# Expert weights cast to bf16 in DRAM during an earlier stage, then loaded on SyncE's queue

## The edit

The f32 weights of experts 1 to 7 are cast to bf16 by 42 DMAs from DRAM to DRAM (six pieces per expert, the same pieces as before) on GpSimd's queue, one after every second of the 88 units, from unit 2 to unit 84. In the last stage SyncE waits for all casts and loads the bf16 pieces on its own queue, those of expert e (from 2 on) once the matmuls of expert e-2 are over. Expert 0 is still loaded from f32 on GpSimd's queue. The pair loads of the shared expert keep their places among the units.

```diff
@@ -35,7 +35,8 @@
 FBLK = ((0, 512), (512, 512), (1024, 384))
 MT = NT
 NEAR = 5
-WPIECES = ((0, 1), (2, 3), (4,), (5,))
+WPIECES = 6
+CASTS = [(e, j) for e in range(1, E) for j in range(WPIECES)]
 NG = NHEAD // 4
 KEYS = [(qb, g, kc) for qb in range(NTG) for g in range(NG) for kc in range(NT)]
 NKEY = len(KEYS)
...
@@ -90,6 +92,9 @@
     sw_down_h = nc.dram_tensor("sw_down", [2816, D], F32, kind="ExternalInput")
     out_h = nc.dram_tensor("out", [T, D], F32, kind="ExternalOutput")
     xn_d = nc.dram_tensor("xn_d", [T, D], BF16, kind="Internal")
+    wg_d = nc.dram_tensor("wg_d", [E, D, 1408], BF16, kind="Internal")
+    wu_d = nc.dram_tensor("wu_d", [E, D, 1408], BF16, kind="Internal")
+    wdn_d = nc.dram_tensor("wdn_d", [E, 1408, D], BF16, kind="Internal")
 
     def sb(name, shape, dtype, stack, side=None):
         if side is None:
@@ -306,14 +311,21 @@
 
     def weight_piece(e, j):
         b = e % 2
-        if j < 4:
-            dst, src = (weg[b], w_gate_h) if j < 2 else (weu[b], w_up_h)
-            c0 = (j % 2) * 4
-            return (dst.ap()[:, c0 * 1408:(c0 + 4) * 1408].rearrange("p (c f) -> p c f", c=4),
-                    src[e, c0 * 128:(c0 + 4) * 128, :].rearrange("(c p) f -> p c f", p=128))
-        f0, f1 = (0, 6) if j == 4 else (6, NFM)
-        return (wed[b].ap()[:, f0 * D:f1 * D].rearrange("p (c f) -> p c f", c=f1 - f0),
-                w_down_h[e, f0 * 128:f1 * 128, :].rearrange("(c p) f -> p c f", p=128))
+        kind, dst, src = weight_rows(e, j, (w_gate_h, w_up_h, w_down_h) if e == 0
+                                     else (wg_d, wu_d, wdn_d))
+        c0, c1 = dst
+        to = (weg, weu, wed)[kind][b]
+        w = D if kind == 2 else 1408
+        return (to.ap()[:, c0 * w:c1 * w].rearrange("p (c f) -> p c f", c=c1 - c0),
+                src.rearrange("(c p) f -> p c f", p=128))
+
+    def weight_rows(e, j, tensors):
+        kind = j // 2
+        c0, c1 = ((0, 4), (4, 8), (0, 4), (4, 8), (0, 6), (6, NFM))[j]
+        return kind, (c0, c1), tensors[kind][e, c0 * 128:c1 * 128, :]
+
+    def weights_there(e):
+        return ("_first", 32) if e == 0 else (str(e % 2), 32 * ((e + 1) // 2))
 
     def wd_chunk(f):
         return (wd_a, f * D) if f < WDA else (wd_b, (f - WDA) * D)
@@ -541,10 +553,10 @@
             b = e % 2
             k0 = e * MT
 
-            def tile(t, e=e, k0=k0, b=b):
+            def tile(t, e=e, k0=k0, b=b, there=weights_there(e)):
                 k = k0 + t
                 if t == 0:
-                    te.wait_ge(S[f"dwg{b}"], 32 * (e // 2 + 1))
+                    te.wait_ge(S["dwg" + there[0]], there[1])
                     te.wait_ge(S["a_x0"], e + 1)
                     xT = xgT0[b]
                 else:
...
@@ -1251,18 +1263,27 @@
                 load_pair(0)
             elif i == 9:
                 load_pair(1)
-        for p in range(2, NFS // 2):
-            g.wait_ge(S["t_xu"], 8 * (p - 1))
-            load_pair(p)
-            if p == 5:
+        def cast_piece(n):
+            e, j = CASTS[n]
+            kind, _, src = weight_rows(e, j, (w_gate_h, w_up_h, w_down_h))
+            _, _, dst = weight_rows(e, j, (wg_d, wu_d, wdn_d))
+            g.dma_start(dst, src).then_inc(S["d_cast"], 16)
+
+        for n in range(len(CASTS)):
+            m = 2 * n + 2
+            g.wait_ge(S["t_xu"], m)
+            if m % 8 == 0 and m // 8 + 1 < NFS // 2:
+                load_pair(m // 8 + 1)
+            if m == 32:
                 g.wait_ge(S["t_ls"], E)
                 load_down(wd_a[:, :], 0, WDA)
+            cast_piece(n)
         g.wait_ge(S["t_xu"], NUNIT)
         load_down(wd_b[:, 0:7 * D], WDA, WDA + 7)
         load_down(wd_b[:, 7 * D:14 * D], WDA + 7, NFS)
         def load_piece(e, j):
             dst, src = weight_piece(e, j)
-            g.dma_start(dst, src).then_inc(S[f"dw{'gguudd'[2 * (j // 2)]}{e % 2}"], 16)
+            g.dma_start(dst, src).then_inc(S[f"dw{'gud'[j // 2]}_first"], 16)
 
         def gather(dst, e, t, done):
             g.indirect_dma_start(dst[:, :], None, xn_d[:, :],
@@ -1292,12 +1313,7 @@
         for e in range(E):
             k0 = e * MT
 
-            def load_next(t, e=e):
-                if e + 1 < E:
-                    for j in WPIECES[t]:
-                        load_piece(e + 1, j)
-
-            def tile(t, e=e, k0=k0, load_next=load_next):
+            def tile(t, e=e, k0=k0):
                 k = k0 + t
                 if t == 0 and e + 2 < E:
                     g.wait_ge(S["t_x0"], e + 1)
@@ -1308,10 +1324,6 @@
                 if 1 <= t and t + 2 < MT:
                     g.wait_ge(S["t_x1"], 15 * e + (t if t >= 3 else 0))
                     gather(xgr[t % 2], e, t + 2, f"d_gr{t % 2}_{e}")
-                if t == 0 and e >= 1:
-                    g.wait_ge(S["t_y"], 2 * k0)
-                if t < len(WPIECES):
-                    load_next(t)
                 g.wait_ge(S["a_y"], k + 1)
                 g.wait_ge(S["v_y"], k + 1)
                 if t >= 1:
@@ -1320,9 +1332,7 @@
                     out_h[:, :], bass.IndirectOffsetOnAxis(ap=slot_col(tok_idx, e, t), axis=0),
                     y_sb[k % 2][:, :], None, compute_op=ALU.add).then_inc(S[f"d_sc_{e}"], 16)
 
-            def rest(n, e=e, k0=k0, load_next=load_next):
-                for t in range(n, len(WPIECES)):
-                    load_next(t)
+            def rest(n, e=e, k0=k0):
                 if n <= 2 and e + 1 < E:
                     g.wait_ge(S["t_x1"], 15 * (e + 1))
                     for t in range(n, 3):
@@ -1363,6 +1373,13 @@
                          ).then_inc(S["doa"] if b == 0 else S["dob"], 16)
         sy.wait_ge(S["doa"], 16 * (NT // 2))
         sy.wait_ge(S["dob"], 16 * (NT // 2))
+        sy.wait_ge(S["d_cast"], 16 * len(CASTS))
+        for e in range(1, E):
+            if e >= 2:
+                sy.wait_ge(S["t_y"], 2 * MT * (e - 1))
+            for j in range(WPIECES):
+                dst, src = weight_piece(e, j)
+                sy.dma_start(dst, src).then_inc(S[f"dw{'gud'[j // 2]}{e % 2}"], 16)
 
     with ExitStack() as st_sem:
         S = {nm: st_sem.enter_context(nc.semaphore(nm)) for nm in SEM_NAMES}
```

More of the change, by code:

```diff
@@ L75 @@
     "v_g", "v_gt", "v_y", "d_g00", "d_g01", "d_g1", "d_g2", "g_scd",
+    "dwg_first", "dwu_first", "dwd_first", "d_cast",
     "dwg0", "dwg1", "dwu0", "dwu1", "dwd0", "dwd1",
@@ L566, in gate_up @@
                     if t == 0 and blk == 0:
-                        te.wait_ge(S[f"dwu{b}"], 32 * (e // 2 + 1))
+                        te.wait_ge(S["dwu" + there[0]], there[1])
                     for c in range(NC8):
@@ L607, in tile @@
                 if t == 0:
-                    te.wait_ge(S[f"dwd{b}"], 32 * (e // 2 + 1))
+                    te.wait_ge(S["dwd" + there[0]], there[1])
                 down(0, 4)
```

## What the kernel has to compute

```python
xn = layernorm(x)                                   # x: (8, 2048, 1024), one batch entry per core
x  = x + attention(xn) + moe(xn)

# attention: 16 heads of 64, each projection through 32 harmonics (rank 32)
# moe: 8 experts, top 2, F = 1408, D = 1024, all weights f32
logits = xn @ gate_w.T
topk_w, topk_i = top_k(softmax(logits), 2)          # normalised, times 2.5
combine[t, topk_i] = topk_w
g = silu(xn @ w_gate[e]) * (xn @ w_up[e])
y = sum_e combine[:, e] * (g @ w_down[e])
y = y + swiglu_mlp(xn, sw_gate, sw_up, sw_down)     # shared expert, F = 2816
```

## Baseline

| | |
|---|---|
| time, median of 3 runs (range) | 1626.98 us (1624.0 to 1627.77) |
| profiled execution: time, span of the slowest core (6) | 1621.85 us, 1619.9 us |
| spans of the 8 cores | 1594.4 to 1619.9 us |
| busy: PE, ACT, DVE, POOL | 90%, 51%, 31%, 13% |
| DMA queue of GpSimd (q0, software_dynamic) | 63728 packets, 119.81 MB, 45.6% of 16 engines' span |
| DMA queue of SyncE (q1, hardware_dynamic) | 9216 packets, 29.36 MB, 5.8% |
| HBM | 205.29 MB read, 31.98 MB written |
| scatters `out<-y_sb` of core 6 | 37 (one per tile of 128 tokens) |
| weight pieces: `weg`, `weu`, `wed` (two sizes), median issue to landing | 17.2, 30.1, 28.1 and 18.3 us |
| loads of the shared expert's pairs: `ws_g`, `ws_u`, 512 KB each | 6.2 and 8.0 us |

### Profiler output for the unedited kernel

The page is one execution under the profiler, slowest core; times in us unless marked ns, Lnnn a source line. Parts: engine busy times, 40 slices in busy tenths (PEclk is TensorE's granted clock), DMA queues, the critical chain, the costliest instruction groups (busy, mean ns, idle before and its releaser), DMA issues.

```text
span 1619.9 us, 26172 instructions; the slowest of 8 cores (1594.4 to 1619.9 us)
## 1 busy us (share of the span) xinstructions
PE 1457.5 (90%) x9179; PEld 617.6 (38%) x9347; DVE 496.1 (31%) x871; ACT 828.2 (51%) x924; POOL 212.7 (13%) x189
## 2 busy tenths in 40 slices
PE   2657999999999999999899999999989988899895
PEld 2432333333333333333234444455445444445443
DVE  6644555533333333333311112222222212122221
ACT  3655888788989889888700002323222322223231
POOL 2430000000000000000000001222323222212111
PEclk9766999999999999999789999999999999999998
DMA  5630022023122102200499437979898999898932
GB/s 170 148 87 1 1 27 28 1 27 48 32 27 27 19 9 27 27 1 2 82 174 227 139 113 132 169 116 184 136 183 136 193 152 177 146 184 135 187 52 43
DMA packets 73225, 152.60 MB, mean 94 GB/s; under 512 B 3648, under 2 KB 26176, under 8 KB 72960
## 3 DMA queue, kind: packets, MB, share of 16 engines
q0 software_dynamic: 63728, 119.81, 45.6%
q1 hardware_dynamic: 9216, 29.36, 5.8%
q10 hardware_dynamic: 144, 1.61, 0.3%
HBM read 205.29 MB, written 31.98 MB: 146 GB/s over the span
## 4 chain that ended last, share of the span: by engine, by line
PE 70%; DMA 17%; issue 5%; DVE 3%; ACT 2%; POOL 1%; DVEq 0%; ACTq 0%; POOLq 0%; PEldq 0%; SPq 0%
PE p_f L480 19%; DMA out<-y_sb,tok_idx 10%; PE p_s L429 10%; PE p_o L516 9%; PE p_pv L443 8%; PE p_y L586 7%; PE p_g L560 6%; PE p_u L569 6%; DMA wed<-w_down 3%; DMA xgr<-xn_d,tok_idx 3%; PE p_xt L533 1%; PE p_q L362 1%; DMA x_tm<-x 1%; ACT p_sb L1156 1%; DMA xn_d<-xnh_tm 1%
## 5 line engine op out<-in xcount | busy, mean ns | idle before, releaser
L1156 ACT ACTIVATE p_sb<-p_s,bias 128x1024 bf16<-128x1024 f32 x512 | 539.3, 1115 | 62.4 <-PE p_s L429 59.5
L586 PE MATMUL p_y<-wed,gT 128*128 128x512 bf16 x777 | 192.9, 389 | 19.2 <-DMA wed<-w_down 16.9
L560 PE MATMUL p_g<-weg,xgT 128*128 128x512 bf16 (+1 forms) x874 | 194.7, 363 | 14.4 <-PEq L632 8.5
L429 PE MATMUL p_s<-qp,resk 32*128 32x512 bf16 x1024 | 202.3, 392 | 5.5 <-ACT p_sb L1156 4.4
L569 PE MATMUL p_u<-weu,xgT 128*128 128x512 bf16 (+1 forms) x875 | 192.7, 361 | 0.5
L480 PE MATMUL p_f<-xnh_fm,ws_g 128*128 128x512 bf16 x664 | 171.6, 385 | 9.9 <-issue 5.4
L480 PE MATMUL p_f<-xnh_fm,ws_u 128*128 128x512 bf16 x660 | 169.3, 383 | 7.2 <-issue 7.2
L1063 DVE SCALAR_TENSOR_TENSOR g_tm<-silu,list_w,p_u 128x512 bf16<-128x512 bf16 (+1 forms) x111 | 78.0, 703 | 288.7 <-PE p_u L569 143.4
L1194 ACT ACTIVATE xgT<-p_xt 128x1024 bf16<-128x1024 bf16 x37 | 37.9, 1023 | 220.4 <-PE p_xt L533 220.4
L1188 ACT ACTIVATE silu<-p_g 128x512 bf16<-128x512 f32 (+1 forms) x111 | 62.3, 561 | 156.7 <-PE p_g L560 156.2
L429 PEld LDWEIGHTS p_s<-qp,resk 32*128 32x128 bf16 x1024 | 48.8, 91 | 227.5 <-issue 227.5
(11 more groups left out here) (200 smaller groups left out, 1144.6 us busy)
## 6 DMA issues: line engine op xcount, KB each, us to landing
weg<-w_gate POOLq DMA_DIRECT2D x16, 1408.0 KB, 17.2
weu<-w_up POOLq DMA_DIRECT2D x16, 1408.0 KB, 30.1
wed<-w_down POOLq DMA_DIRECT2D x8, 1536.0 KB, 28.1
wed<-w_down POOLq DMA_DIRECT2D x8, 1280.0 KB, 18.3
x_tm<-x SPq DMA_DIRECT2D x16, 512.0 KB, 5.8
x<-x SPq DMA_DIRECT2D x16, 512.0 KB, 5.3
out<-o SPq DMA_DIRECT2D x16, 512.0 KB, 5.9
ws_g<-sw_gate POOLq DMA_DIRECT2D x11, 512.0 KB, 6.2
```

The source lines that it names most:

```text
L429: mm = te.matmul(p_s[pr][:, j * 512:(j + 1) * 512], resk4[r0:r0 + 32, kc * 128:(kc + 1) * 128], qp[r0:r0 + 32, g * T + qb * 512:g * T + qb ...
L560: mm = te.matmul(p_g[n % 2][:, 0:fn], xT[:, c * 128:(c + 1) * 128], weg[b][:, c * 1408 + f0:c * 1408 + f0 + fn], start=(c == 0), stop=(c = ...
L586: mm = te.matmul(p_y[half][:, :], gT[k % 2][:, f * 128:(f + 1) * 128], wed[b][:, f * D + half * 512:f * D + half * 512 + 512], start=(f == ...
L1156: s.activation(p_sb[k % 4][:], p_s[k % 2][:, :], AF.Exp, scale=0.125, bias=bias128[:]).then_inc(S["a_exp"], 1)
```

## On the chip

The edit saved 1.1% of the run time.

The time after the change is 1608.81 us (median of 4 runs, 1602.01 to 1611.78) against 1627.27 us before (4 runs): a ratio of 0.9885, 95% interval 0.9847 to 0.9922. The kernel is 18.5 us faster.

What follows compares the result with a forecast made beforehand. The prediction took TensorE to set the last stage's time, with DMA engines mostly free in the merged stage. Sum: 1627 - 34 + 3, about 1596 us; better clock and starts made 1592 likeliest, range 1570 to 1622.

Steps and rivals of the forecast that it cites:

- The last stage should gain about 34 us: Last stage: 25 us of DMA waits and most of 10 us of small stalls go; sequencer's 8.5 us stay; gain about 34.
- The reasons given for it (half the bytes, another queue, earlier issue): Last stage: experts 1 to 7 read 60.6 MB of bf16, half the bytes, on another queue, issued once a buffer is free.
- The casts should take 463 of 550 free microseconds: Merged stage: casting 60.6 MB at 131 GB/s takes 463 us of all engines, with about 550 us free.
- The rate of 131 GB/s: Merged stage: DMA engines 13% busy deliver 17 GB/s, so about 131 GB/s at full share.
- The shared pairs should still land in time: Merged stage: shared expert's pair loads, issued 59 us ahead on the casts' queue, land in time; one cast 11 per 14.8 us.
- 3 us allowed for late loads: Allowance of 3 us for late loads and instruction fetches; nothing added for TensorE and ScalarE.
- the case in which casts take twice as long as it thought: Merged stage: casts take 22 us against 14.8, `wd_b` late, 300 us more less overlap, about 1850 us; slower 0.16.
- 4 us taken off for a better clock and earlier starts: Whole kernel: clock and starts somewhat better than counted move the sum from about 1596 to 1592 us.

## Looking back

### Why the prediction was right in direction, and where its sum was off

The prediction said 1592 us, within 1570 to 1622; measured were 1608.8 us. It forecast 35 us of gain and there were 18.5. It had the gain of the last stage right and left the loss ahead of that stage out of its sum. That the time still lies in the range is owed to the width of the range: no term of the sum stood for the wait that took half of the gain.

The main cause of the measured outcome is two-fold. The last stage lost its DMA waits: with half the bytes to read per expert it runs 33.0 us shorter on the slowest core. And about half of the gain is given back before that stage starts (10.3 us on that core in the profiled run, 22.5 us on the mean of the cores), because the 42 casts keep the DMA engines full (share 1.02) through the merged stage. On the slowest core a cast lands 45 to 50 us after its issue in the second half of the stage, and the shared expert's second weight block `wd_b`, issued behind them, lands after 44 us instead of 27. TensorE waits 13.6 to 27.4 us for it, by core. With the last six casts left out (expert 7 then read expert 6's bf16 copies, so the last stage moved the same bytes) that wait vanished and the time was 1584.2 us (0.977 of the kernel before). With the casts alone and the old loads the kernel took 1643.2 us (1.012 of it). The two effects add up.

Point by point:

- **The last stage should gain about 34 us: right.** The prediction counted 25 us of waits for `w_down` and gathered rows and most of 10 us of small stalls and low clock, with the 8.5 us of the sequencer to stay. Measured: 33.0 us less, no DMA wait, sequencer 8.8 us.
- **The reasons given for it (half the bytes, another queue, earlier issue): only the first one counts.** With the bf16 pieces issued by GpSimd at the old places, the kernel had the same ratio (0.9886 against 0.9885) and the same stage (581.6 against 582.0 us). What hurt before was a loop: slow scatters (20 us each in the chain) held back GpSimd, GpSimd issued the `w_down` piece late, and that piece took 17 us in a full queue. Faster transfers undo every link of it. Whether they are faster for reading half the bytes or for not casting any more is not separated by a run. The Trainium skill, DMA: Bandwidth & Descriptors, section "SWDGE vs HWDGE vs iDMA", says that a DMA that casts can be issued from GpSimd only; every DMA that casts here is issued from it, and no run tries another engine. By that rule a bf16 copy is what makes SyncE's queue possible, and here that freedom was worth nothing.
- **The casts should take 463 of 550 free microseconds: the step that failed.** The rate of 131 GB/s was read from f32 loads into SBUF in a stage that was 13% busy. Into DRAM the same pieces go at about 110 GB/s: from 760 to 790 us, where nearly all that moves is casts, 3.20 MB took 97.2% of 30 us. The whole stage says nearly the same: in 300 to 768 us the queue moved 53.46 MB in 1.012 x 468 = 474 us of full share. The 9.4 MB of shared weights among them took 58 to 72 us at 161 GB/s (13.37 MB in 40.1% of 207 us in the kernel before, 768 to 975 us) or 131, so 44.0 MB of casts took 402 to 416 us, 106 to 110 GB/s. By that rate the 60.6 MB need 551 us, all that was free, and a run of four casts and one pair, 6.8 MB, needs about 60 us where the units leave 58.4. So the time to landing grew from 14.6 us to 50 us on core 6, and the backlog was never worked off while casts came. Twenty casts sent to SBUF instead took the share from 1.03 to 0.79 at the same pace and removed the wait. Short packets in place of long ones did not help: with the rows of the bf16 copies 16 bytes further apart the rate was 111 GB/s instead of 113, and the kernel was 1.8% slower than with the change, since a queue that is already full passes on even a small loss.
- **The shared pairs should still land in time: right but for 2.5 us, and near the edge.** On core 6 the gate half of a pair landed 25.8 us after issue in the median, 38.7 at most, against 59 us of lead, and the merged stage ended on the mean of the cores when it did before (784.8 us). On two of the eight cores TensorE waited 0.3 and 2.5 us for an up half; with the rate 2% lower, in the kernel with the rows further apart, it waited 5.7 to 14.3 us on every core.
- **3 us allowed for late loads: the term that was mis-sized.** The last stage started 10.3 us later on core 6 in the profiled run and 22.5 us on the mean of the cores. The 10.3 us flatter it: on that core the merged stage happened to end 5.1 us earlier than in the profile before (most of that was there before the first cast), so from its end to the last stage 15.4 us were lost. The prediction put `wd_b` only into the case in which casts take twice as long as it thought. It needs much less: the later load of `wd_b` is issued with 31 us in hand before TensorE wants it and takes 27 us on a queue without backlog, so 4 us of backlog are enough for a wait, and the casts left 17 on the core that waited least.
- **4 us taken off for a better clock and earlier starts: nothing showed them.** They brought the sum from 1596 to 1592 us; the last stage started later on every core.
- **The sum with measured terms**: 1627 - 33.0 + 10.3 + 3.2 = 1607.5 us, against 1608.8. The last 3.2 us lie between the last gate matmul and the end of the span, and 2.8 of them behind the issue of the last scatter (16.0 us instead of 13.2). They are there in all three kernels whose experts' loads are on SyncE's queue (on core 6 26.9 us, 26.5 with 36 casts, 26.0 with the rows further apart) and in none of the four with them on GpSimd's (23.0 to 23.7 us); what makes them stays open.

The main open question is what makes DRAM the slower destination. A load from f32 reads two bytes for each that it writes to SBUF; a cast into DRAM also writes that byte to DRAM. Counted so, the bytes to and from DRAM are nearly alike, 2 x 151 = 302 GB/s for loads, 3 x 110 = 330 GB/s for casts. That would fit a limit of the memory on the sum, but no run separates it from a cost of its own for writes to DRAM. The Trainium skill, HBM Reference, section "Specifications (TRN2)", gives about 358 GB/s per core for a memory that two cores share; by an estimate from that figure, if reads and writes count alike, a cast from DRAM to DRAM could go at 119 GB/s at most (358 / 3) and a load into SBUF at 179; the runs here had 110 and 151 to 161, so they agree with it as a bound.

### What to carry to other kernels

An underused stage is only a free place for a transfer if the rate is known for that very transfer: same source, same destination, all cores at work. Look at the transfers that stand behind the new ones in the queue, with their lead: the stage that took the casts lost at most 2.5 us, and TensorE then waited up to 27 us for the first load behind it. And leave room at the end: six casts fewer of 42 were worth as much again as the whole change had brought, before any cost of bringing the weights of that one expert some other way.

### What the runs showed that was not expected

- A cast from DRAM to DRAM of a contiguous 1.44 MB piece went as 64 packets of over 8 KB, in four visible waves, and the first three, each alone, took 16.4, 14.6 and 14.3 us; as about 512 packets of one row the first took 15.5 us. The busy tenths of the engines from 171 to 186 us after the change, core 6, and the issue:

```profile
DMA  0010009990009990006999995000999999400030
...
wg_d<-w_gate POOLq DMA_DIRECT2D x1, 1408.0 KB, 14.6
```

- Once no DMA wait is left, the cores agree: seven cores, each with 36 tiles, ran the last stage in 565.8 to 566.4 us, where before they took 598.0 to 608.5 us; core 6, with 37, took 582.0.
- DMA engines at full share for 600 us took nothing measurable from TensorE, VectorE or ScalarE as long as the stage's own weights landed in time: the merged stage ended at 784.8 us on the mean of the cores, as before, and the kernel with 20 casts into SBUF and 22 into DRAM had the ratio 0.9998.
